# Last tile: third and fourth H2 blocks by token halves, the first half's last layer ahead, one product in plain fp32

### Which function is being tuned?

```python
# x: (8, 1024, 128); H = 128, hidden = 512; tlin(x, w, s) = x @ w.T * s, w ternary
x = x + layernorm(retention(layernorm(x)))      # q, k, v projections with a decay mask
t = layernorm(x)
h = silu(tlin(t, w1, s1)) * tlin(t, w2, s2)     # 512 wide
h = gelu(tlin(h, h1, sh1))                      # H1
h = gelu(tlin(h, h2, sh2))                      # H2
x = x + layernorm(tlin(h, w3, s3))              # last layer, back to 128
```

### Which lines change?

In the last tile, H2 blocks 2 and 3 are each computed in two halves of 256 tokens, in the order block 2 first half, block 3 first half, block 2 second half; then comes the last layer of the first half, then block 3 of the second half, then the first half's transposes and the second half's last layer. ScalarE and VectorE follow this order, and the scaling of a half (`last_scaled`) moves into it. VectorE makes all low parts by halves, and does the layer norm of the tile before in two pieces between them. Block 3 of the second half has no rounded copy and no low part: its product with the last layer's weights is one matmul of plain fp32 (`w_raw` and `h_g`) instead of two of `fp32r`.

```diff
@@ -139,7 +139,9 @@
         ps_z = [[bank(f"ps_z{p}{i}") for i in range(2)] for p in range(2)]
-        LAST_H, LAST_W, LAST_T = [ps_h[1], ps_att[1]], [ps_z[0][1], ps_z[1][0]], [ps_z[1][1], ps_z[0][0]]
+        LAST_H = {(2, 0): ps_h[0], (3, 0): ps_att[1], (2, 1): ps_z[1][0], (3, 1): ps_h[1]}
+        LAST_W, LAST_T = [ps_z[0][1], ps_h[0]], [ps_z[1][1], ps_z[0][0]]
         HALF_X, HALF_Y = [ps_att[0], ps_h[0]], [ps_h[1], ps_z[0][0]]
@@ -471,7 +473,7 @@
                 inverse_root(behind, 3)
                 gelu_low(tile, 1, 2)
-                pool.wait_ge(hc_lo_last, count(tile) + 1)
+                pool.wait_ge(hc_lo_last, count(tile) + 2)
                 residual2(behind)
             t0, t1 = (0, 0), (0, 1)
@@ -665,16 +667,30 @@
                 for m in range(1, K):
                     gelu(tile, m, 1)
                 ffn_scaled(behind)
-                for m in range(K - 1):
+                for m in range(K - 2):
                     gelu(tile, m, 2)
-                s_m = scales[:, S_H2 + K - 1:S_H2 + K]
                 act.wait_ge(w3_ps, TILES - 1)
-                wait(act, *low_done(1, tile, K - 1))
-                for h in range(2):
-                    act.wait_ge(h2_ps, count(tile, K) + h)
-                    nc.scalar.activation(h_g[K - 1][:, half(h)], LAST_H[h][:, half(h)], ACT.Gelu, scale=s_m).then_inc(gelu2_done, 1)
-                    nc.scalar.activation(hc_hi[:, K - 1, half(h)], LAST_H[h][:, half(h)], ACT.Gelu, scale=s_m).then_inc(hc_hi_done, 1)
+                def gelu_half(number, m, h, rounded=True):
+                    s_m = scales[:, S_H2 + m:S_H2 + m + 1]
+                    act.wait_ge(h2_ps, count(tile, K, number))
+                    wait(act, *low_done(1, tile, m))
+                    nc.scalar.activation(h_g[m][:, half(h)], LAST_H[m, h][:, half(h)], ACT.Gelu, scale=s_m).then_inc(gelu2_done, 1)
+                    if rounded:
+                        nc.scalar.activation(hc_hi[:, m, half(h)], LAST_H[m, h][:, half(h)], ACT.Gelu, scale=s_m).then_inc(hc_hi_done, 1)
+                gelu_half(3, 2, 0)
+                gelu_half(4, 3, 0)
+                gelu_half(5, 2, 1)
+                last_scaled(0)
+                gelu_half(6, 3, 1, rounded=False)
+                last_scaled(1)
+            def last_scaled(h):
+                act.wait_ge(w3_ps, TILES + h)
+                nc.scalar.activation(ffnT[:, half(h)], LAST_W[h][:, half(h)], ACT.Identity, scale=scales[:, S_3:S_3 + 1]).then_inc(ffnT_done, 1)
             def low_summed(i):
@@ -746,9 +762,6 @@
             xsT_copied((1, 0))
             silu_rounded(t0, 3)
             steps(first_body, body, without_attention, last_body, act.Fori)
-            for h in range(2):
-                act.wait_ge(w3_ps, TILES + h)
-                nc.scalar.activation(ffnT[:, half(h)], LAST_W[h][:, half(h)], ACT.Identity, scale=scales[:, S_3:S_3 + 1]).then_inc(ffnT_done, 1)
             act.wait_ge(result_done, TILES - 1)
             for h in range(2):
@@ -984,19 +997,25 @@
                 gelu_low(behind, K - 1, 2)
                 gelu_low(tile, K - 1, 1)
                 ffn_stats(behind)
+                def last_low(number, m, h):
+                    dve.wait_ge(hc_hi_done, count(tile, K, number))
+                    lo_part(hc_lo[:, m, half(h)], h_g[m][:, half(h)], hc_hi[:, m, half(h)], hc_lo_last)
+                def behind_normed(chunks):
+                    for c in chunks:
+                        last = nc.vector.tensor_scalar(ffn_n[:, c, :], ps_ffn[:, chunk(c)], mean_var[:, 3, c, 0:1],
+                                                       rstd[:, 3, c:c + 1], sub, mult)
+                    return last
+                last_low(3, 2, 0)
+                last_low(4, 3, 0)
                 dve.wait_ge(ln_rstd[3], count(behind))
                 dve.wait_ge(result_done, count(before(behind)))
-                for c in range(CHUNKS):
-                    last = nc.vector.tensor_scalar(ffn_n[:, c, :], ps_ffn[:, chunk(c)], mean_var[:, 3, c, 0:1],
-                                                   rstd[:, 3, c:c + 1], sub, mult)
-                last.then_inc(ffn_n_done, 1)
-                dve.wait_ge(hc_lo_done, count(tile, K - 1, K - 2))
-                dve.wait_ge(hc_hi_done, count(tile, K, K - 1))
-                lo_part(hc_lo[:, K - 2, :], h_g[K - 2][:], hc_hi[:, K - 2, :], hc_lo_done)
-                for h in range(2):
-                    dve.wait_ge(hc_hi_done, count(tile, K) + h)
-                    lo_part(hc_lo[:, K - 1, half(h)], h_g[K - 1][:, half(h)], hc_hi[:, K - 1, half(h)], hc_lo_last)
+                behind_normed((0, 1))
+                last_low(5, 2, 1)
+                behind_normed((2, 3)).then_inc(ffn_n_done, 1)
             nc.vector.memset(neg_half[:], -0.5).then_inc(consts_done, 1)
             nc.vector.memset(ones[:], 1.0).then_inc(consts_done, 1)
@@ -1393,29 +1412,29 @@
                     last_layer(before(tile))
                     hidden_layer(tile, 0, 2)
                     ffn_transposed(before(tile))
-                    for m in range(1, K - 1):
-                        hidden_layer(tile, m, 2)
-                    pe.wait_ge(hc_hi_done, count(tile, K, K - 2))
-                    pe.wait_ge(x1_done, TILES)
-                    for h in range(2):
+                    hidden_layer(tile, 1, 2)
+                    def hidden_half(m, h):
                         for k in range(K):
-                            part(LAST_H[h][:, half(h)], W_H2 + k * hidden + (K - 1) * P, hb_hi[:, k, half(h)], k == 0, False)
-                            last = part(LAST_H[h][:, half(h)], W_H2 + k * hidden + (K - 1) * P, hb_lo[:, k, half(h)], False, k == K - 1)
+                            at = W_H2 + k * hidden + m * P
+                            part(LAST_H[m, h][:, half(h)], at, hb_hi[:, k, half(h)], k == 0, False)
+                            last = part(LAST_H[m, h][:, half(h)], at, hb_lo[:, k, half(h)], False, k == K - 1)
                         last.then_inc(h2_ps, 1)
-                    pe.wait_ge(ffnT_done, count(before(tile)))
-                    def last_half(h, blocks):
+                    IN_TURN = {(0, 0): 1, (0, 1): 1, (1, 0): 2, (1, 1): 2, (2, 0): 3, (3, 0): 4, (2, 1): 5}
+                    LOW_IN_TURN = {(2, 0): 1, (3, 0): 2, (2, 1): 3}
+                    def last_products(h, blocks):
                         for k in blocks:
-                            if k < K - 1:
-                                pe.wait_ge(hc_hi_done, count(tile, K, k + 1))
+                            pe.wait_ge(hc_hi_done, count(tile, K, IN_TURN[k, h]))
+                            part(LAST_W[h][:, half(h)], W_3 + k * P, hc_hi[:, k, half(h)], k == 0, False)
+                            if k < 2:
                                 wait(pe, *low_done(2, tile, k))
                             else:
-                                pe.wait_ge(hc_hi_done, count(tile, K) + h)
-                                pe.wait_ge(hc_lo_last, count(tile) + h)
-                            part(LAST_W[h][:, half(h)], W_3 + k * P, hc_hi[:, k, half(h)], k == 0, False)
-                            last = part(LAST_W[h][:, half(h)], W_3 + k * P, hc_lo[:, k, half(h)], False, k == K - 1)
-                        if K - 1 in blocks:
-                            last.then_inc(w3_ps, 1)
+                                pe.wait_ge(hc_lo_last, count(tile) - 1 + LOW_IN_TURN[k, h])
+                            last = part(LAST_W[h][:, half(h)], W_3 + k * P, hc_lo[:, k, half(h)], False, (k, h) == (K - 1, 0))
+                        return last
                     def last_transposed(h):
                         pe.wait_ge(ffnT_done, count(tile) + h)
@@ -1423,10 +1442,23 @@
                             last = nc.tensor.transpose(LAST_T[h][:, chunk(c)], ffnT[:, chunk(c)], table[:, C_IDENT:C_IDENT + P])
                         last.then_inc(ffn_ps, 1)
-                    last_half(0, range(K))
-                    last_half(1, range(K - 1))
+                    pe.wait_ge(hc_hi_done, count(tile, K, 1))
+                    hidden_half(2, 0)
+                    pe.wait_ge(x1_done, TILES)
+                    hidden_half(3, 0)
+                    hidden_half(2, 1)
+                    pe.wait_ge(ffnT_done, count(before(tile)))
+                    last_products(0, range(K)).then_inc(w3_ps, 1)
+                    pe.wait_ge(hc_hi_done, count(tile, K, 2))
+                    hidden_half(3, 1)
                     last_transposed(0)
-                    last_half(1, (K - 1,))
+                    last_products(1, range(K - 1))
+                    pe.wait_ge(gelu2_done, count(tile, K, 6))
+                    at = W_3 + (K - 1) * P
+                    nc.tensor.matmul(LAST_W[1][:, half(1)], w_raw[:, at:at + P], h_g[K - 1][:, half(1)],
+                                     start=False, stop=True).then_inc(w3_ps, 1)
                     last_transposed(1)
                 t0, t1, t2 = (0, 0), (0, 1), (1, 0)
```

### What did one profiled run look like?

The page is one execution under the profiler, slowest core; times in us unless marked ns, Lnnn a source line. Parts: engine busy times, 40 slices in busy tenths (PEclk is TensorE's granted clock), DMA queues, the critical chain, the costliest instruction groups (busy, mean ns, idle before and its releaser), DMA issues.

```text
span 444.4 us, 8096 instructions
## 1 busy us (share of the span) xinstructions
PE 435.0 (98%) x2272; PEld 363.1 (82%) x2272; DVE 362.2 (81%) x1073; ACT 324.3 (73%) x589; POOL 265.6 (60%) x226
## 2 busy tenths in 40 slices
PE   8999999999999999999999999999999999999994
PEld 8778878888888888888888888888888888888773
DVE  6877978899888889888897988889888887786725
ACT  4675877777777787677877777787777777766864
POOL 4655675467675656767465576646657664535453
PEclk9999999999999999999999999999999999999999
DMA  8200013111121211112121111212111120100011
GB/s 294 99 0 26 1 49 96 49 53 53 43 93 47 95 47 48 47 48 94 47 95 47 48 47 47 95 47 89 49 48 51 47 97 1 34 15 1 1 47 52
DMA packets 25447, 25.38 MB, mean 57 GB/s; under 512 B 3152, under 2 KB 19920, under 8 KB 25168
## 3 DMA queue, kind: packets, MB, share of 16 engines
q1 hardware_dynamic: 24720, 24.63, 16.7%
q10 hardware_dynamic: 704, 0.47, 0.4%
HBM read 16.92 MB, written 4.24 MB: 48 GB/s over the span
## 4 chain that ended last, share of the span: by engine, by line
PE 86%; DVE 4%; ACT 3%; issue 2%; POOL 1%; POOLq 0%; DVEq 0%; ACTq 0%
PE ps_h L1257 48%; PE ps_z L1257 18%; PE ps_att L1229 3%; PE ps_att L1218 3%; PE ps_z L1187 3%; PE ps_att L1207 3%; PE ps_att L1220 2%; PE ps_att L1197 2%; PE ps_z L1168 2%; PE ps_att L1168 1%; DVE gate L863 1%; DVE h_a L871 1%; ACT h_g L587 1%; ACT ha_hi L575 1%; DVE ha_lo L788 0%
## 5 line engine op out<-in xcount | busy, mean ns | idle before, releaser
L587 ACT ACTIVATE h_g<-ps_h,scales 128x512 f32<-128x512 f32 x127 | 87.3, 688 | 59.6 <-PE ps_h L1257 59.1
L1257 PE MATMUL ps_h<-ha_hi,w_hi 128*128 128x512 f32 x256 | 102.0, 398 | 0.1
L1257 PE MATMUL ps_h<-hb_hi,w_hi 128*128 128x512 f32 (+1 forms) x256 | 101.6, 398 | 0.0
L1257 PE MATMUL ps_h<-ha_lo,w_hi 128*128 128x512 f32 x256 | 100.2, 392 | 0.5 <-DVE ha_lo L788 0.5
L1257 PE MATMUL ps_h<-hb_lo,w_hi 128*128 128x512 f32 (+1 forms) x256 | 99.4, 389 | 0.0
L380 POOL TENSOR_TENSOR hc_lo<-h_g,hc_hi 128x512 fp32r<-128x512 f32 x47 | 61.4, 1306 | 48.4 <-DVE ha_lo L788 26.2
L380 POOL TENSOR_TENSOR hb_lo<-h_g,hb_hi 128x512 fp32r<-128x512 f32 x48 | 60.8, 1282 | 23.8 <-ACT hb_hi L589 16.2
L374 POOL TENSOR_TENSOR rstd<-var_eps,neg_half 128x4 f32<-128x4 f32 x45 | 45.5, 1011 | 34.6 <-DVE var_eps L785 32.8
L788 DVE TENSOR_TENSOR ha_lo<-h_a,ha_hi 128x512 fp32r<-128x512 f32 x59 | 50.9, 863 | 9.6 <-ACT ha_hi L575 8.1
L569 ACT ACTIVATE tanh_z<-ps_z,half_s 128x512 f32<-128x512 f32 x63 | 43.4, 689 | 19.6 <-PE ps_z L1257 19.3
L1257 PEld LDWEIGHTS ps_h<-ha_hi,w_hi 128*128 128x128 f32 x256 | 48.1, 188 | 11.4 <-ACT ha_hi L575 0.5
(11 more groups left out here) (189 smaller groups left out, 814.8 us busy)
## 6 DMA issues: line engine op xcount, KB each, us to landing
rows_all<-rows SPq DMA_DIRECT2D x12, 512.0 KB, 3.6
x_late<-x SPq DMA_DIRECT2D x15, 256.0 KB, 2.4
out<-result SPq DMA_DIRECT2D x15, 256.0 KB, 2.6
x_in<-in_x SPq DMA_DIRECT2D x14, 256.0 KB, 2.8
xT<-in_xT SPq DMA_DIRECT2D x12, 256.0 KB, 3.0
w_raw<-in_ffn_w SPq DMA_DIRECT2D x2, 1024.0 KB, 8.9
w_raw<-in_ffn_w SPq DMA_DIRECT2D x1, 512.0 KB, 5.9
x_third<-in_x SPq DMA_DIRECT2D x1, 256.0 KB, 6.1
```

Source lines behind the costliest of these rows:

```text
L587: nc.scalar.activation(h_g[m][:], ps_h[m % 2][:], ACT.Gelu, scale=s_m).then_inc(done, 1)
L1257: return nc.tensor.matmul(out, w, half if exact else half.bitcast(F32), start=start, stop=stop)
```

### What were the times without the change?

| what | us |
|---|---|
| median of 3 runs (446.45 to 446.77) | 446.48 |
| the profiled execution's own time | 446.5 |
| its span | 444.4 |
| TensorE busy | 435.0 (98%) |
| VectorE, ScalarE, GpSimd busy | 362.2, 324.3, 265.6 |
| granted TensorE clock, mean | 0.998 |
| TensorE busy from 431.00 to 438.20 | 6.96 of 7.20 |
| TensorE busy from 438.20 to the end | 0.44 of 6.20 |
| one GELU of 128x256 on ScalarE in the last tile | 0.47 to 0.49 |
| low parts of the last tile on VectorE, one 128x512 and two 128x256 | 1.48 together |

### Faster or slower?

About level: a run takes 0.2% more time than it did.

The kernel after takes 447.89 us (median of 22 runs, 445.94 to 448.42), beside 446.62 us for the kernel before (22 runs, 446.08 to 447.35). The ratio is 1.002, 95% interval 1.0012 to 1.0028: slower. The two medians lie 1.27 us apart and the two means (447.50 and 446.65 us) 0.85 us, because the times after stand in two groups: 16 runs between 447.3 and 448.5 us, 6 between 445.9 and 446.8 us, as fast as the kernel before. The profiled execution (447.93 us) is one of the upper group, so its trace shows what costs the time.

A forecast was written before the change was run, and what follows sets the result against it. TensorE was taken to bound the stage, its last product setting the end. Terms of -0.4, -0.15, +0.1 and +0.25 summed to -0.2 us, with 446.25 us forecast, range 445.7 to 446.65.

The forecast's parts named there:

- The end moves with the last product of the second half: Last tile: only a chain of small steps follows that product, which starts at 437.89 and ends about 438.17 us.
- The removed wait for the third block's low part: TensorE's queue at 436.12 us: about 0.4 us lost there before, which the change removes.
- The break in the products for the first half's transposes: TensorE, last tile: the break no longer stands right ahead of the last product, saving 0.1 to 0.2 us.
- The plain fp32 product: Last product of the second half: two records, 0.35 us to the end, about 0.25 us more than the two products replaced.
- The third block in halves: TensorE, last tile: 16 products of 0.12 us against 8 of 0.23 us, about 0.1 us more.
- The sum for the last tile: Gains and costs on TensorE together: -0.4 - 0.15 + 0.1 + 0.25 = -0.2 us.
- The first half: Last tile: ready over a microsecond earlier, but it does not end last, so its earlier store gives nothing.
- The strongest way to a slower time: The fp32 product's passes don't overlap with weight loads: 1.2 us instead of 0.55, about 446.9 us; slower by over 0.2%: 0.06.

### Why was the prediction wrong?

The forecast was 446.25 us, no change, because the last tile gains 0.2 us of work; the measured time is 447.89 us, 1.3 us slower than before.

The main cause is not in the work that the change moves. Most of TensorE's code stands in an `If`, the last tile too, and behind it comes the code of an `Else`, which TensorE jumps over when its last matmul is issued. **TensorE's jump out of the `If` fetches two blocks of code, and the second fetch gets in front of one DMA engine's part of the last store.** In the trace of the new order, 17 of that store's 272 packets, one sixteenth and so one of 16 DMA engines' part, start at 444.30 us, when the second fetch's packet (443.10 to 444.31 us) ends; the others are done by 443.6 us. The last store then takes 3.2 us from issue to landing instead of 1.9 us, and SyncE's wait for it grows from 1.5 to 2.9 us. With one wait on a semaphore behind TensorE's last transposes, which only delays the jump by about a microsecond, the new order takes 446.39 us, and the old order with the same wait 446.59 us. And the old order, untouched in TensorE's work but with its last store issued 0.2 us later behind the jump's start, takes 448.89 us, again with 17 packets of 272 held up.

The new order falls into this because its jump is 3.65 us long and not 3.85 us in the two traces, while the last store is issued 3.32 us after the jump's start in both: the second fetch, which follows the jump's end, comes 4.30 us after the jump's start instead of 4.73 us. What makes the jump shorter is its first fetch. In the eight profiles of the two kernels and their variants the jump ends 1.45 to 1.53 us after that fetch's packet; in the trace of the new order this packet gets ahead of 17 packets of tile 14's store (tile 14 is the last but one), in that of the old order it starts right behind that store's packets. Putting the store of tile 14 back to where it stood relative to the jump made the jump 3.95 us long and the time 446.24 us. The rule is not the whole of it: with that store moved later in the kernel before, 33 of its packets came behind the first fetch, but the fetch itself came late, the jump was 4.20 us long, and the median stayed (446.72 us). Why the fetch came late there is open. With jumps of 3.3 to 4.2 us in the eight profiles, the cause fits 16 of the 22 runs lying in an upper group and 6 in a lower one; no trace shows which of them met the fetch.

The Trainium skill's page "Runtime: NRT & Kernel Launch", section "Instruction fetch mechanics", says that each engine fetches its code in blocks of 16 KiB through a DMA queue of its own, and that a taken branch to a page that is not there must wait for the fetch. The traces agree for TensorE's queue: 11 packets of 16384 bytes each, 0.18 MB together, and 3.3 to 4.2 us for this jump in eight profiles.

Point by point:

- "The end moves with the last product of the second half" is the step that failed. It holds up to the issue of the last store, which came 3.32 us behind the last transposes' start before and 3.31 us after. It took for granted that a store takes the same time whenever it is issued: the time from issue to landing grew from 1.9 to 3.2 us. The sum has no term for TensorE's jump, which the trace of before shows with 3847 ns.
- The removed wait for the third block's low part was right and too small. The forecast for this gain was 0.4 us. Before, the product behind the wait stood 0.50 us after the one ahead of it instead of 0.12, and the next three gaps were 0.19, 0.14 and 0.19 us instead of 0.12: together 0.54 us. After, all of the first half's products stand 0.12 us apart.
- The break in the products for the first half's transposes was forecast to give 0.1 to 0.2 us by its new place. It gave about 0.07 us: from the product ahead of it to the product behind it are 0.33 us before and 0.26 us after.
- The plain fp32 product was nearly right: two records, 0.22 us apart, 0.60 us from start to end (0.55 forecast), 0.20 us more than two rounded products in a running queue (0.12 + 0.28 = 0.40). The sum put this cost at 0.25 us, though its own 0.55 us would give 0.15.
- The third block in halves took 0.95 and 0.96 us, 1.91 us against 1.82 us in one piece; 0.1 us more was forecast.
- The sum for the last tile, from the last transpose of tile 14 to the last transpose of all, is 9.33 or 9.34 us in the four profiles of the old order and 9.00 or 9.01 us in the four of the new one: 0.33 us less, where 0.2 us was forecast. With the jump delayed in both kernels the medians differ by 0.20 us (446.59 and 446.39), the forecast's own number; with 0.33 us less work in the traces and overlapping intervals, that agreement is in part luck.
- The first half was forecast to be ready over a microsecond earlier, with an earlier store that gives nothing. Counted from tile 14's transposes, its own transposes came 1.18 us earlier (7.07 us instead of 8.25), but its store was issued only 0.34 us earlier (11.46 us instead of 11.80), as much as the whole end moved: in both orders VectorE makes the first half's result behind the second half's statistics.
- The strongest way to a slower time that the forecast named, an fp32 product of 1.2 us, did not happen.

### What carries over to other kernels?

Follow the end of a kernel to the landing of its last store, and look there at the DMA rows named "instruction" and at the branch records of every engine: an engine that has finished its work may still be fetching code over the DMA engines that carry the result. If a change of a few tenths at the end of one engine gives more than a microsecond, compare the time from the issue to the landing of the last store before comparing any work. And keep the fetches of a jump out of a long conditional away from the last store; here one wait on a semaphore, which moved the second fetch behind the store's packets, was enough. A jump well ahead of the store was not tried.

### What did the runs show of the hardware?

- One code fetch can hold up one DMA engine's part of a store while it runs, and the delay of the last landing is longer than the fetch: beside a store that is not held (1.9 us from issue to landing) it was 1.4 us in the kernel after, with a fetch of 1.21 us, and 2.1 us in the kernel before with its last store issued later, with a fetch of 0.88 us. In that second run the fetch packet ran from 444.18 to 445.05 us, the first of the 17 packets started at 445.04, and the last landed at 446.27 us, 2.1 us behind the fetch's start; in the kernel after, it was 2.2 us. Those 17 packets stood still even before the fetch's packet shows, since the store's other packets were done at 443.8 us; what held them until 444.18 us is not in the records.
- The 17 packets then took 0.55 us (in the kernel after) and 0.75 us (before, with the late store) from the first start to the last. Why they come no faster is not shown.
- TensorE's jump over the code of the `Else` took 3.3 to 4.2 us in eight profiles. The first fetch's packet started 0.9 to 1.8 us after the jump's start, and the second one's 0.65 to 1.47 us after the jump's end.
- The Trainium skill's page "DMA: Bandwidth & Descriptors", section "Queues, rings and completion order", says that a DMA engine takes turns between its queues and hands over whole packets at a time. The traces agree so far: in the kernel after and in the kernel before with the late store, the held 17 packets start within 0.02 us of the end of the 16 KB fetch, and the other 255 are on time.
